# Spectral stage: short VectorE operations spread between halves of the maxima and marks, and the product with the weights' spectrum reads PSUM

**Trace summary.** One profiled execution on the slowest core, in us unless ns is written; L12 is line 12 of the kernel. 1 busy time (PEld: TensorE's weight loads), 2 busy tenths in 40 slices (PEclk: granted clock), 3 DMA queues, 4 the chain that ended last, 5 costly groups with the idle time before them and its releaser, 6 DMA issues.

```text
span 821.8 us, 10558 instructions
## 1 busy us (share of the span) xinstructions
PE 764.2 (93%) x3384; PEld 550.2 (67%) x3384; DVE 577.7 (70%) x1291; ACT 409.6 (50%) x743; POOL 264.1 (32%) x196
## 2 busy tenths in 40 slices
PE   3879999999999999999999999999997889999975
PEld 1335778778888888888888888887774445455432
DVE  4998874667897386566657737642457999999983
ACT  7794753564755355255354445521223646566531
POOL 0001121023453342433333333321211445444451
PEclk9999999999999999999999999999999989999997
DMA  8464210012322022113103201120252535665301
GB/s 209 141 235 141 73 51 1 1 39 74 106 79 103 19 84 81 35 39 104 63 15 100 78 26 52 38 72 1 64 128 65 130 95 136 154 155 140 79 26 38
DMA packets 31285, 67.26 MB, mean 82 GB/s; under 512 B 4800, under 2 KB 5184, under 8 KB 31232
## 3 DMA queue, kind: packets, MB, share of 16 engines
q1 hardware_dynamic: 31232, 66.60, 28.1%
HBM read 45.61 MB, written 4.19 MB: 61 GB/s over the span
## 4 chain that ended last, share of the span: by engine, by line
PE 66%; DVE 22%; issue 5%; ACT 3%; POOL 2%; DMA 1%; SPq 0%; DVEq 0%; POOLq 0%; ACTq 0%
PE ps L666 19%; PE ps L668 19%; PE ps L667 19%; DVE mark L1001 2%; DVE pp L959 2%; DVE top L983 2%; POOL pn L1097 1%; DVE wl L1042 1%; PE ps L637 1%; DVE stats L535 1%; DVE st L837 1%; PE ps L882 1%; DMA lb<-in_lora_attn_b 1%; DVE pc L1088 1%; PE ps L1113 1%
## 5 line engine op out<-in xcount | busy, mean ns | idle before, releaser
L666 PE MATMUL ps<-x_hi,w_hi 128*128 128x512 f32 x448 | 176.2, 393 | 0.2 <-POOL w_lo L523 0.2
L668 PE MATMUL ps<-x_hi,w_lo 128*128 128x512 f32 x448 | 174.7, 390 | 0.0
L667 PE MATMUL ps<-x_lo,w_hi 128*128 128x512 f32 x448 | 174.4, 389 | 0.0
L782 POOL TENSOR_TENSOR h_lo<-hf,h_hi 128x512 fp32r<-128x512 f32 x56 | 73.9, 1320 | 244.6 <-ACT h_hi L777 244.5
L791 DVE TENSOR_TENSOR acc<-acc,ps 128x512 f32<-128x512 f32 x112 | 76.4, 685 | 73.4 <-PE ps L668 73.4
L770 DVE TENSOR_TENSOR hf<-hf,ps 128x512 f32<-128x512 f32 x56 | 38.4, 686 | 86.9 <-PE ps L668 86.9
L523 POOL TENSOR_TENSOR w_lo<-wt,w_hi 128x512 fp32r<-128x512 f32 x42 | 62.3, 1484 | 113.9 <-ACT w_hi L516 113.9
L666 PEld LDWEIGHTS ps<-x_hi,w_hi 128*128 128x128 f32 x448 | 84.1, 188 | 21.7 <-issue 4.0
L668 PEld LDWEIGHTS ps<-x_hi,w_lo 128*128 128x128 f32 x448 | 84.1, 188 | 17.9
L667 PEld LDWEIGHTS ps<-x_lo,w_hi 128*128 128x128 f32 x448 | 84.2, 188 | 17.3
L666 PE MATMUL ps<-w_hi,h_hi 128*128 128x512 f32 x224 | 87.9, 393 | 1.9 <-DVE acc L717 1.4
(11 more groups left out here) (150 smaller groups left out, 1352.2 us busy)
## 6 DMA issues: line engine op xcount, KB each, us to landing
codes_sb<-in_codes SPq DMA_DIRECT2D x40, 256.0 KB, 3.0
scale_sb<-in_scale_rows SPq DMA_DIRECT2D x80, 128.0 KB, 2.9
kc<-ku SPq DMA_DIRECT2D x64, 128.0 KB, 2.4
kx<-ku SPq DMA_DIRECT2D x32, 256.0 KB, 3.8
lft<-in_lora_ft SPq DMA_DIRECT2D x14, 512.0 KB, 4.4
acc<-in_x SPq DMA_DIRECT2D x4, 1024.0 KB, 8.4
ctx<-in_ctx SPq DMA_DIRECT2D x16, 256.0 KB, 3.8
out<-fin SPq DMA_DIRECT2D x16, 256.0 KB, 3.8
```

Of the source, the lines that this page charges most:

```text
L666: nc.tensor.matmul(bank, hi, rhs_hi, start=start, stop=False)
L667: nc.tensor.matmul(bank, hi, rhs_lo, start=False, stop=False)
L668: return nc.tensor.matmul(bank, lo, rhs_hi, start=False, stop=stop)
L782: nc.gpsimd.tensor_tensor(h_lo[:, c % 2, i], hf[:, i], h_hi[:, c % 2, i].bitcast(F32), ALU.subtract).then_inc(hlo_done, 1)
```

**Old kernel.**

- median of 3 runs: 821.62 us (819.18 to 824.54)
- the profiled execution: 823.87 us
- its span, first to last instruction: 821.8 us
- busy PE, DVE, ACT, POOL: 764.2, 577.7, 409.6, 264.1 us
- mean granted TensorE clock: 0.982 of full speed
- first block: to about 615 us
- spectral stage, whose instructions the change moves: about 615 to 822 us

**Reference program.**

```
x = x + attn(layernorm(x))                     # large matmuls, not touched
q, k, v = layernorm(x), ctx, ctx               # per sequence and channel, 64 positions
corr = ifft(fft(q) * conj(fft(k))).real
w, idx = top_k(corr, 8);  w = softmax(w)
out[pos] = sum_i w_i * v[min(idx_i + pos, 63)]
x = x + out
logits = layernorm(x) @ route_w.T              # 8 experts, best one
out = onehot(best) * logit * (layernorm(x) @ A.T) @ Bw
x = x + out
```

**Patch.** Three things are done.

1. On DVE the short operations are cut into functions of their own and set apart from those on which they depend. The eight maxima and the eight marks are cut into halves of four; less-the-best (`dve_less`) moves from the next slot into this one, between the marks' halves, and the router's steps go around the second half. Negation (`dve_negate`) goes to the head of the next slot.
2. `dve_same` reads the weights' spectrum from the PSUM banks in place of `wu`. ACT still makes `wu`, for `pn`; `dve_same` still waits for that copy. The banks are now free only after `dve_same` (`psame` in the place of `w_copied`).
3. ACT's slot is written in another order, and starts at another point of the pipeline. PE's and POOL's and SP's orders stay.

```diff
+    def dve_mean(dve, t, b):
+        dve.wait_ge(ln3, 3 * t + 1)
         nc.vector.bn_aggr(mv3[:, b], st3[:, b]).then_inc(ln3, 1)
...
+    emptied = (ku_copied, psame, prod, lag_copied, h_copied, fin_done, x3_done)
...
+    def wait_for_last(pe, bank, kind, n):
+
+        k = bank.index((kind, n))
         if k > 0:
-            user, m = wide[k - 1]
-            if user == FORWARD:
-                pe.wait_ge(ku_copied, m + 1)
-            elif user == BACKWARD:
-                pe.wait_ge(w_copied, m + 1)
-            else:
-                pe.wait_ge(prod, m + 1)
+            user, m = bank[k - 1]
+            pe.wait_ge(emptied[user], m + 1)
...
-    def dve_top(dve, t, b):
+    def dve_top(dve, t, b, half):
 
         corr = ps[:, CORR].rearrange("p (r l) -> p r l", l=L)
         dve.wait_ge(corr_ready, t + 1)
-        for r in range(8):
+        for r in range(4 * half, 4 * half + 4):
             mm = nc.vector.max(top[:, b, r], corr[:, r])
         mm.then_inc(top_done, 1)
...
         act.wait_ge(w_ready, t + 1)
-        if real(t - 1):
-            act.wait_ge(psame, t - 1)
+        if real(2 * (t - 1)):
             act.wait_ge(pcross, 2 * (t - 1))
         nc.scalar.copy(wu[:, b], pair(KW)).then_inc(w_copied, 1)
...
-        nc.vector.tensor_tensor(pc[:, b], wu[:, b], ku[:, t % KU_RING], ALU.mult).then_inc(psame, 1)
+        nc.vector.tensor_tensor(pc[:, b], pair(KW), ku[:, t % KU_RING], ALU.mult).then_inc(psame, 1)
```

More of the change, by code:

```diff
@@ L845, in pool_pow, with dve_square, dve_residual, dve_shift @@
         nc.gpsimd.tensor_tensor(pw3[:, b], ve3[:, b], half[:, 0:1], ALU.pow).then_inc(pow3, 1)
-    def dve_rstd(dve, t, b):
[L848 to L851, removed]
+    def dve_square(dve, t, b):
+        dve.wait_ge(pow3, t + 1)
+        nc.vector.tensor_tensor(na3[:, b], pw3[:, b], pw3[:, b], ALU.mult).then_inc(scaled3, 1)
+    def dve_residual(dve, t, b):
+        dve.wait_ge(scaled3, 4 * t + 1)
+        nc.vector.scalar_tensor_tensor(out=nb3[:, b], in0=na3[:, b], scalar=-0.5, in1=ve3[:, b],
+                                       op0=ALU.mult, op1=ALU.mult).then_inc(scaled3, 1)
+    def dve_rstd(dve, t, b):
+        dve.wait_ge(scaled3, 4 * t + 2)
+        nc.vector.scalar_tensor_tensor(out=rs3[:, b], in0=nb3[:, b], scalar=1.5, in1=pw3[:, b],
+                                       op0=ALU.add, op1=ALU.mult).then_inc(scaled3, 1)
+    def dve_shift(dve, t, b):
+        dve.wait_ge(scaled3, 4 * t + 3)
         nc.vector.scalar_tensor_tensor(out=nm3[:, b], in0=mv3[:, b, 0:1], scalar=-1.0, in1=rs3[:, b],
@@ L939, in pe_ku @@
             pe.wait_ge(folded, PER * NG)
-        wait_for_wide(pe, FORWARD, t)
+        wait_for_last(pe, wide, FORWARD, t)
         by_sequence(pe, KW, KU, ctx[:, b]).then_inc(ku_ready, 1)
@@ L991, in dve_top_less, with dve_negate, dve_mark @@
                                 ALU.subtract).then_inc(topd_done, 1)
-        nc.vector.tensor_scalar(ntop[:, b], top[:, b, :, 0], -1.0, None, ALU.mult).then_inc(topd_done, 1)
-    def dve_mark(dve, t, b):
+    def dve_negate(dve, t, b):
+        dve.wait_ge(top_done, 2 * t + 2)
+        nc.vector.tensor_scalar(ntop[:, b], top[:, b, :, 0], -1.0, None, ALU.mult).then_inc(negated, 1)
+    def dve_mark(dve, t, b, half):
         corr = ps[:, CORR].rearrange("p (r l) -> p r l", l=L)
-        dve.wait_ge(top_done, t + 1)
+        dve.wait_ge(top_done, 2 * t + half + 1)
         if real(t - 1):
             dve.wait_ge(weighed, t - 1)
-        for r in range(8):
+        for r in range(4 * half, 4 * half + 4):
             mm = nc.vector.match_replace(rows(mark, b)[:, r], top[:, b, r], corr[:, r], MARK)
@@ L1043, in dve_weigh @@
                                        op0=ALU.is_equal, op1=ALU.mult).then_inc(weighed, 1)
[L1045 to L1055, removed]
     def pe_lags(pe, t, b):
         pe.wait_ge(weighed, t + 1)
-        wait_for_misc(pe, LAGS, t)
+        wait_for_last(pe, misc, LAGS, t)
         for j in range(KT):
@@ L1067, in pe_w @@
         pe.wait_ge(lag_copied, t + 1)
-        wait_for_wide(pe, BACKWARD, t)
+        wait_for_last(pe, wide, BACKWARD, t)
         by_sequence(pe, KW, WU, wts[:, b]).then_inc(w_ready, 1)
@@ L1597, in _ @@
                         x_stats(dve, NCH + c - 1)
-            dve_top_less(dve, 0, 0)
-            dve_mark(dve, 0, 0)
+            dve_less(dve, 0, 0)
+            dve_negate(dve, 0, 0)
+            for half in range(2):
+                dve_mark(dve, 0, 0, half)
             dve_sum(dve, 0, 0)
+            dve_invert(dve, 0, 0)
             dve_add(dve, NG - 1, NCH - 1, 0)
@@ L1628, in piece @@
                 if a := at(0, 1):
-                    dve_top(dve, *a[:2])
+                    dve_top(dve, *a[:2], 0)
+                if a := at(0, 1):
+                    dve_top(dve, *a[:2], 1)
                 if a := at(1, 1):
@@ L1632, in piece @@
                 if a := at(0, 1):
-                    dve_mark(dve, *a[:2])
+                    dve_mark(dve, *a[:2], 0)
                 if a := at(3):
-                    dve_route(dve, *a[:2])
+                    dve_best(dve, *a[:2])
+                if a := at(0, 1):
+                    dve_less(dve, *a[:2])
+                if a := at(3):
+                    dve_ties(dve, *a[:2])
+                if a := at(0, 1):
+                    dve_mark(dve, *a[:2], 1)
+                if a := at(3):
+                    dve_first(dve, *a[:2])
+                if a := at(3):
+                    dve_chosen(dve, *a[:2])
+                if a := at(3):
+                    dve_hidden(dve, *a[:2])
             slots(dve, piece, 4)
```

125 lines of the change are left out of this document (71 added, 54 removed).

**Predicted.** VectorE was taken as the bound at 10.70 us a slot. Eleven regular slots gave -0.8, the two odd slots -1.9 and -0.5, the drain -0.3: together -3.5, so 821.62 - 3.5 = 818.1 us, range 810 to 824.

**Effect.** Change in run time: -0.56%.

| | before | after |
|---|---|---|
| median of 20 runs each | 822.47 us (819.12 to 826.38) | 817.99 us (813.73 to 820.34) |
| the profiled execution | 823.87 us | 818.46 us |
| its span | 821.8 us | 816.2 us |
| regular slot | 10.70 us | 10.54 us |

The ratio is 0.9944, its 95% interval 0.993 to 0.9959. The forecast was 818.1 us. Its mechanism is there: `pc` shorter, `wl` longer, the pairs set apart. Two terms taken as nearly nothing, the start and the drain, were not, and they nearly cancel. That the forecast is met to 0.1 us is luck: it stood on 821.62 us for the kernel before, the median of 3 runs, less 3.5. The median of 20 is 822.47, and the difference of the medians is 4.5; the two errors, 0.85 and 1.0 us, cancel.

The account below looks back on a forecast made before the run.

Parts of the forecast that it names:

- the start and the drain: Spectral stage's ends: start nothing, or half a microsecond either way; drain -0.3 us, between 0 and -1.
- Part 1, the order: VectorE, spectral stage: dependent short operations set apart, three pairs fewer at 0.12 us, 0.36 us less per slot (0 to 0.5).
- Part 2, `pc`: VectorE: `pc` reading PSUM no longer contends with GpSimd, taking 1.15 us; 0.54 us less per slot (0 to 0.60).
- a PSUM operand is held off as well: Rival, VectorE: the change does not shorten `pc`, `pn` still pushed, `wl` free; -0.36 a slot, 816.9 us; chance 0.05.
- Part 3, `wl`: VectorE: `wl` now falls behind the second `pn`'s start and is held; 0.83 us more per slot (0 to 1.01).
- The slot at 678 us: Longer slot of 11.69 us: `wl` now comes earlier, ahead of `pn`, and is not held; -1.9 us.
- The slot at 646 us: Odd slot where `pc` was free and `wl` was held 1.01: -0.36 and -0.18, so -0.5 us.
- The other slots: Eleven slots counted as regular: 10.70 to 10.63 us, -0.07 each, -0.8 us together.
- `en` late: Rival, ScalarE: a late copy of `ku` delays `ex`, `en` and `wl`, slots get longer; 830 us; chance 0.08.
- `wl` not held: Rival, VectorE: `wl` is not held beside `pn`; 813.9 us with TensorE at 10.28 a slot, 808.1 with 9.80; chance 0.18.
- floor of 10.28 us: TensorE's list needs 10.70 - 0.42 = 10.28 us a slot, perhaps less; with it the rival `wl` not held gives 813.9 us.

Follow-up runs that it names:

- `wl` from PSUM: The changed kernel with `wl` multiplying by the correlations in PSUM, not the softmax weights in SBUF (for timing only; weights left out of the result): 808.86 us, 0.9824.
- old ScalarE order: The changed kernel with ScalarE's slot in the order of before, under the new VectorE order: 816.9 us, 0.9944.
- two pairs put back: The changed kernel with `zs` again between `nm` and `rz`, so `nb`, `rs` and `zs`, `rz` are dependent neighbours: 822.44 us, 1.0001.
- order alone: The changed kernel with `pc` reading `wu` in SBUF again and the banks free after the copy: 820.15 us, 0.997.
- `ku` first: The changed kernel with `wl` right behind the first four marks and, on ScalarE, the copy of `ku` ahead of the exponential of `topd`: 808.2 us, 0.9842.
- `wl` behind marks: The changed kernel with `wl` moved right behind the first four marks, ahead of the router's first step: 811.27 us, 0.9868.
- PSUM alone: The kernel before with `pc` reading PSUM and the banks free only after it, all orders as before: 824.74 us, 1.0016.
- `wl` behind `topd`: The changed kernel with `wl` moved after the first four marks, the router's first step and `topd`: 815.09 us, 0.991.

**Why the forecast was right, step by step.**

**Part 1, the order**: predicted -0.36 us a slot, measured -0.42 (all that is left of 10.70 to 10.54 once `pc`, -0.56, and `wl`, +0.82, are taken off). Undoing two pairs cost 0.24. Right, and it is the only part that pays in the regular slot.

**Part 2, `pc`**: predicted -0.54 and two `pn` of 2.5 to 2.6 us, measured -0.56 and 2.50. The rival that a PSUM operand is held off as well is refuted by `pc` and by `wl` from PSUM.

**Part 3, `wl`**: predicted +0.83 by distances from `rz`, measured +0.82. `en` was to start at +0.34 and does at +0.33, `wl` at +2.90 and does at +2.86. The Trainium skill's rule in SBUF — State Buffer, section Who interferes with whom, agrees in all runs: with a PSUM operand `wl` takes 0.67, with two in SBUF 1.5.

**The slot at 678 us**: predicted -1.9, measured 10.50 against 11.69, -1.2. This term was mis-sized. I took GpSimd's wide power as 1.99 us long by itself. After, it takes 1.01. Nothing changed in it but its neighbour `pc`: with the new order and `pc` on two SBUF operands it is 1.99 again, with the old order and PSUM 1.02. So `pn` came at 683.70, sooner than I had it, and `wl` at 684.27 was held after all, by 0.55. The 1.99 were the same hold that I had found in `pn` and had not looked for here. A second hold is missing from the forecast, which had `topd` begin when `pn` is over: at 686.32 it lasts 0.41, and takes 0.20 us more than in a regular slot. With both, -0.42 - 0.55 - 0.44 + 0.20 gives the measured -1.2.

**The slot at 646 us**: predicted -0.5, measured 10.19 against 11.2, -1.0; `wl`, held for 1.01 before, lasts 0.89 there, so 0.82 came back where 0.18 were forecast; `topd` at 650.38 is held by 0.20. **The other slots**: -0.16 and not -0.07 each on the mean. I had counted eleven of them at 10.70; two are longer, since they hold the late row statistics, and they went from 15.15 to 14.81 and from 11.36 to 11.19. Together the 13 slots gave -4.0 and not -3.2.

**The start and the drain** were taken as 0 and -0.3; they came as +1.6 and -2.4. In both, the difference goes with where the granted clock is low. The first drain slot went from 10.56 (0.84) to 8.6 (1.00). The kernel with the old ScalarE order has the VectorE list of the change, and its first drain slot is 10.03 at a clock of 0.83; with two pairs put back it is 8.84 at 1.00. So most of this gain goes with the clock and not with VectorE's list. A part is the operand's: the order alone, with `pc` on `wu`, takes 9.58 at 1.00. The start, over six microseconds each, one execution per kernel:

| | start | clock at 624 to 630 | 630 to 636 | 636 to 642 |
|---|---|---|---|---|
| `wl` from PSUM | 19.14 | 0.72 | 1.00 | 1.00 |
| `ku` first | 19.26 | 0.72 | 1.00 | 1.00 |
| `wl` behind marks | 19.44 | 0.72 | 1.00 | 1.00 |
| PSUM alone | 20.25 | 0.85 | 0.86 | 1.00 |
| two pairs back | 20.83 | 0.62 | 0.81 | 1.00 |
| before | 21.24 | 1.00 | 0.99 | 0.73 |
| order alone | 21.84 | 0.53 | 0.90 | 1.00 |
| old ScalarE order | 22.69 | 1.00 | 0.65 | 0.50 |
| `wl` behind `topd` | 22.86 | 1.00 | 0.68 | 0.50 |
| the change | 22.87 | 1.00 | 0.65 | 0.50 |

The three longest starts are the three with the most time at 1.2 GHz. In the change TensorE had waited 2.21 us for the copy of `ku` (to 631.23) just ahead of the stretch with the low clock, but the kernel before had a wait of 2.34 us (for `ex`, to 633.6) too. The table doesn't rank the orders. The traced execution of `wl` behind the marks is the fastest of its six (807.67 us, 0.986; the others 0.976 to 0.980), and that of `wl` behind `topd` the slowest of its six (819.4 us, 0.975; the others up to 0.986). What decides where the clock falls is left open, and no run here sets it by itself. So in one execution start and drain can bring 1 to 3 us either way that no step of the forecast could see. Here they came to -0.8 together, and the stretch ahead of the first `en` to another -0.8; in the ten traces that stretch ends anywhere from 617.5 to 620.5 us. That these cancel or add up as they do is chance.

**The rivals.** `en` late: the wait before it is 1.46 us, none. `wl` not held: not so here, though its price, 808 to 814, was about right: the three kernels with slots of 9.89 came out at 808.2, 808.9 and 811.3. Its floor of 10.28 us by TensorE's list was wrong, as said above: a wait of 0.42 us for `pn` on TensorE shows what that engine has to spare in this order, and not what its list needs.

**What to carry to other kernels.**

Where two engines hold each other off, freeing one instruction moves the others in time: list every later instruction with the same kind of operands and place it against the other engine's work before counting the gain. Move the one that collides to where the other engine is done, and keep it out of the loop that two engines form through their waits; here that took 11.0 us off in place of 4.5. Short dependent instructions on VectorE cost 0.12 us more per pair here, and an independent short one between them took that away for nothing. A trace is one execution: compare its parts with those of another only where they repeat, as the slots do.

**What was not expected of the hardware.**

- A small VectorE instruction with two SBUF operands (`topd`, 64 elements a row) is held like a large one: 0.33 us for 0.13 when it starts near the end of a GpSimd `pn`.
- GpSimd's four-element power takes 1.01 us of it alone and 1.99 beside such a VectorE instruction, so a length read from one slot of a trace may already hold a wait.
- The PSUM operand has a small price of its own on TensorE, whose `ku` now waits for the banks: 0.33 us with the old order, 0.12 to 0.13 in the change and with `wl` behind `topd`, none with `wl` behind the marks.
- At the lower clock level the first correlation of the stage lasts 3.65 us and not 2.00. Where the low clock falls, at 624 to 630 us or at 630 to 642, differs from trace to trace, and the mean clock differs among the executions of one kernel.
